# Transformer block: attention result carried channel-major through DRAM in place of TensorE transposes, with new orders and a new memory layout

**Profiler page.** The page is one execution under the profiler, slowest core; times in us unless marked ns, Lnnn a source line. Parts: engine busy times, 40 slices in busy tenths (PEclk is TensorE's granted clock), DMA queues, the critical chain, the costliest instruction groups (busy, mean ns, idle before and its releaser), DMA issues. The chain is left out here.

```text
span 2039.5 us, 71012 instructions
## 1 busy us (share of the span) xinstructions
PE 1926.4 (94%) x27904; PEld 1575.7 (77%) x27904; DVE 1511.4 (74%) x2913; ACT 1406.0 (69%) x2343; POOL 741.6 (36%) x910
## 2 busy tenths in 40 slices
PE   5789999999999999999999999999999999999985
PEld 3458888777878877888777788787788887778775
DVE  4687777787777778778777777777777777876731
ACT  1457767777776777776677777677777677776763
POOL 3113333334333334433343433333433333343343
PEclk7799999999999999999999999999999999999997
DMA  5333434433333433333343333343334344333200
GB/s 144 74 70 80 89 77 86 85 76 82 81 81 79 93 79 80 79 81 81 82 85 80 79 77 81 80 94 78 77 77 86 76 87 85 78 81 69 56 28 17
DMA packets 132815, 160.60 MB, mean 79 GB/s; under 512 B 29408, under 2 KB 82400, under 8 KB 132576
## 3 DMA queue, kind: packets, MB, share of 16 engines
q1 hardware_dynamic: 130544, 154.13, 35.7%
q10 hardware_dynamic: 2032, 2.69, 0.4%
HBM read 38.21 MB, written 17.83 MB: 27 GB/s over the span
## 5 line engine op out<-in xcount | busy, mean ns | idle before, releaser
L817 DVE TENSOR_REDUCE max_bias<-p_pair 128x4 f32<-128x1024 f32 (+1 forms) x640 | 772.8, 1222 | 262.0 <-PE p_pair L571 139.8
L742 ACT ACTIVATE probs<-p_pair 128x1024 f32<-128x1024 f32 x640 | 634.8, 1026 | 208.4 <-PE p_pair L568 127.6
L964 POOL TENSOR_TENSOR h_lo<-h_f,h_hi 128x512 fp32r<-128x512 f32 x256 | 329.7, 1288 | 507.5 <-ACT h_hi L774 507.5
L571 PE MATMUL p_pair<-stack 49*128 49x256 f32 (+1 forms) x3072 | 319.6, 306 | 39.5 <-DVE max_bias L817 22.7
L774 ACT ACTIVATE h_f<-p_pair,b_s 128x256 f32<-128x256 f32 x512 | 248.8, 486 | 133.1 <-PE p_pair L598 133.1
L571 PEld LDWEIGHTS p_pair<-stack 49*128 49x128 f32 (+1 forms) x3072 | 226.9, 188 | 126.7 <-DVE max_bias L817 59.8
L598 PE MATMUL p_pair<-w_hi,h_hi 64*128 64x256 f32 x2048 | 309.4, 279 | 5.0 <-ACT h_hi L774 2.5
L598 PE MATMUL p_pair<-x_hi,w_hi 64*128 64x256 f32 (+1 forms) x2560 | 302.1, 306 | 9.6 <-DVE x_lo L827 5.2
L598 PE MATMUL p_pair<-w_hi,h_lo 64*128 64x256 f32 x2048 | 305.7, 275 | 0.0
L598 PE MATMUL p_pair<-w_lo,h_hi 64*128 64x256 f32 x2048 | 305.5, 275 | 0.0
L598 PE MATMUL p_pair<-x_hi,w_lo 64*128 64x256 f32 (+1 forms) x2560 | 297.7, 302 | 0.0
(11 more groups left out here) (81 smaller groups left out, 2792.9 us busy)
## 6 DMA issues: line engine op xcount, KB each, us to landing
stack<-qk SPq DMA_DIRECT2D x1536, 64.0 KB, 2.3
xr<-x SPq DMA_DIRECT2D x32, 512.0 KB, 4.2
out<-yf SPq DMA_DIRECT2D x64, 256.0 KB, 2.2
xa<-x SPq DMA_DIRECT2D x31, 512.0 KB, 3.8
shift_rows<-max_t SPq DMA_DIRECT2D x128, 8.0 KB, 1.4
stack<-shift_rows SPq DMA_DIRECT2D x128, 8.0 KB
probs<-w_qkv_t SPq DMA_DIRECT2D x2, 384.0 KB, 5.5
ya<-w ACTq DMA_DIRECT2D x1, 512.0 KB, 8.2
```

The source lines that it names most:

```text
L571: last = nc.tensor.matmul(dst[:, j, col:col + HALF].rearrange("p (a n) -> p a n", a=2), stack[r, stationary, at, kb * P:(kb + 1) * P], two ...
L742: nc.scalar.activation(probs[:, prob_slot(quad, c), :, :], banks("scores", n)[:, :, :], ACT.Exp, scale=SCALE).then_inc(exp_done, 1)
L817: nc.vector.tensor_reduce(dst, src, axis=AX.X, op=ALU.max, negate=True).then_inc(red_done, 1)
L964: nc.gpsimd.tensor_tensor(h_parts[1][:, m:m + 2, :], h_f[:, n % 2, :, :], h_parts[0][:, m:m + 2, :].bitcast(F32), ALU.subtract).then_inc(h ...
```

**Starting point.**

| | us |
|---|---|
| median of 3 runs | 2045.79 |
| lowest and highest | 2036.53, 2051.53 |
| the profiled execution, its own time | 2041.29 |
| its span in the trace | 2039.5 |
| PE matmul busy | 1926.4 (94%) |
| PE weight load busy | 1575.7 (77%) |
| DVE busy | 1511.4 (74%) |
| ACT busy | 1406.0 (69%) |
| POOL busy | 741.6 (36%) |
| DMA bytes moved | 160.60 MB, 79 GB/s |
| mean granted TensorE clock | 0.978 of 2.4 GHz |

**Task.**

```python
def _L0_attn_ref(x, w_qkv, b_qkv, w_out, b_out):   # x: (32, 512, 256) f32, 16 heads of 16
    bi = jnp.arange(L) // 128
    is_global = bi % 24 == 0
    allowed = (bi[:, None] == bi[None, :]) | is_global[:, None] | is_global[None, :]
    mask = jnp.where(allowed, 0.0, -jnp.inf)
    qkv = x @ w_qkv.T + b_qkv
    ...
    scores = jnp.einsum('bhqd,bhkd->bhqk', q * scale, k) + mask
    attn = jax.nn.softmax(scores, axis=-1)
    out = jnp.einsum('bhqk,bhkd->bhqd', attn, v)
    out = out.transpose(0, 2, 1, 3).reshape(B, L, D)
    return out @ w_out.T + b_out

def _L0_ffn_ref(hidden_states, W1, b1, W2, b2):     # 256 -> 1024 -> 256
    h = jax.nn.relu(jnp.einsum('bsh,hi->bsi', hidden_states, W1) + b1)
    return jnp.einsum('bsi,ih->bsh', h, W2) + b2

x = x + _layernorm(_L0_attn_ref(_layernorm(x), L0_attn_w_qkv, L0_attn_b_qkv, L0_attn_w_out, L0_attn_b_out))
x = x + _layernorm(_L0_ffn_ref(_layernorm(x), L0_ffn_W1, L0_ffn_b1, L0_ffn_W2, L0_ffn_b2))
return x
```

**Patch.**

1. The jobs o_t and o2 of PE go away. ACT still copies each quad's product to o_t, now in two buffers. SyncE stores it as 32 rows a head to DRAM (store_o), with the rows of sums going by another transfer to den_q. It loads the 16 channels of 8 heads back with channels on partitions (load_o, into o_ch, which shares its memory with ya). DVE takes reciprocals of den_q (inverse); they go to DRAM and come back broadcast over 16 partitions (store_inv, load_inv). DVE multiplies in SBUF (normal_o), and ACT and DVE split the product into its parts in two halves (o2_hi, o2_lo). The rows of the output projection's weights are permuted on the host to the new order of channels.
2. The orders of all engines are new, and so are the PSUM pairs.
3. The tiles are declared in another order, with paddings, so that their offsets in a partition's memory change; the two planes of stack are 64 bytes further apart than a whole number of 128 bytes.
4. In the first sequence (b == 0) PE also does products of zeros ahead of some jobs (keep_busy).

```diff
+
 ORDER = {
     "PE": [
-        ("scores_max", 16, -2, 2), ("qk", 1, -1, 3), ("scores", 6, -2, 0), ("pv", 0, -2, 1),
-        ("scores", 7, -2, 0), ("scores_max", 17, -2, 3), ("f1", 4, -4, 2), ("scores", 8, -2, 0),
...
+        ("f1", 7, -4, 3), ("scores_max", 1, -1, 2), ("qk", 3, -1, 1), ("scores_max", 2, -1, 0),
+        ("pv", 1, -2, 2), ("scores", 12, -2, 1), ("scores_max", 3, -1, 3), ("f2", 2, -4, 0),
...
     "SP": [
-        ("load_stack", 3, -2), ("load_stack", 4, -2), ("store_row", 0, -2), ("store", 0, -5),
-        ("load_row", 0, -2), ("load_stack", 5, -2), ("load_stack", 6, -2), ("load_xr", 0, -3),
-        ("store_row", 1, -2), ("load_stack", 7, -2), ("load_xa", 0, 0), ("load_row", 1, -2),
-        ("store_row", 2, -2), ("load_row", 2, -2), ("load_stack", 0, -1), ("load_stack", 1, -1),
-        ("load_stack", 2, -1), ("store", 1, -5), ("store_row", 3, -2), ("load_row", 3, -2),
+        ("store_row", 3, -3), ("load_stack", 3, -2), ("load_row", 3, -3), ("store_o", 0, -3),
+        ("store_o", 1, -3), ("load_stack", 4, -2), ("store_row", 0, -2), ("store", 0, -5), ("store_inv", 0, -3),
+        ("store_o", 2, -3), ("load_row", 0, -2), ("load_stack", 5, -2), ("store_o", 3, -3), ("load_inv", 0, -3),
+        ("load_o", 0, -3), ("store_row", 1, -2), ("store_inv", 1, -3), ("load_o", 1, -3), ("load_inv", 1, -3),
+        ("load_stack", 6, -2), ("load_stack", 7, -2), ("load_row", 1, -2), ("load_xa", 0, 0),
+        ("load_xr", 0, -3), ("store_row", 2, -2), ("load_stack", 0, -1), ("load_row", 2, -2),
+        ("load_stack", 1, -1), ("load_stack", 2, -1), ("store", 1, -5),
...
 CROSSED = ("op", "f1", "f2", "qk", "v")
-LIN_UNITS = ("max_t", "o_t", "o2", "op", "x2", "f1", "f2", "x1", "qk", "v")
-
-PRODUCTS = {"max_t": 4, "o_t": 4, "o2": 1, "op": 1, "x2": 1, "f1": 4, "f2": 2, "x1": 1, "qk": 2, "v": 1}
-READ = {"scores_max": 20, "scores": 20, "max_t": 4, "pv": 4, "o_t": 4, "o2": 1, "op": 1, "x2": 1, "f1": 8, "f2": 2,
+LIN_UNITS = ("max_t", "op", "x2", "f1", "f2", "x1", "qk", "v")
+
+PRODUCTS = {"max_t": 4, "op": 1, "x2": 1, "f1": 4, "f2": 2, "x1": 1, "qk": 2, "v": 1}
+READ = {"scores_max": 20, "scores": 20, "max_t": 4, "pv": 4, "op": 1, "x2": 1, "f1": 8, "f2": 2,
         "x1": 1, "qk": 4, "v": 1}
+
+IDLE = {"x1": 16, "qk": 4, "scores_max": 5}
...
         w_hi, w_lo = sb("w_hi", [P, WCOLS], F32R), sb("w_lo", [P, WCOLS], F32R)
         w_parts = (w_hi, w_lo)
         ident = sb("ident", [P, P])
+
+        stacks = sb("stacks", [P, 2, PAIRS * L + 16], F32R)
+        stack = stacks[:, :, 0:PAIRS * L].rearrange("p a (n l) -> p a n l", l=L)
...
+        ya = sb("ya", [P, KB, D])
+        o_ch = ya[:, :, :].rearrange("p (c a) n -> p c (a n)", c=KD)
+        inv_b = sb("inv_b", [P, KD, L])
+        DT = QUADS * L // P
+        den_q, inv_q = sb("den_q", [P, KD, 2, DT]), sb("inv_q", [P, KD, 2, DT])
+        o_rows = nc.dram_tensor("o_rows", [KD, H // 2, 32, L], F32, kind="Internal").ap()
+        inv_rows = nc.dram_tensor("inv_rows", [KD, H // 2, L], F32, kind="Internal").ap()
         bqk_s, b1_s = sb("bqk_s", [P, 4]), sb("b1_s", [P, KF])
-        b2_s = sb("b2_s", [P, D])
-        minus_half, eps = sb("minus_half", [P, KB]), sb("eps", [P, KB])
         xa = sb("xa", [P, KB, D])
         x1_t = [sb(f"x1_{n}", [P, KD, L], F32R) for n in ("hi", "lo")]
-
-
-        qk = sb("qk", [P, 2, 4, L], F32R)
...
-        stack = sb("stack", [P, 2, PAIRS, L], F32R)
-
-        max_bias = sb("max_bias", [P, 2, 4 * KB + D])
+        o_t = sb("o_t", [P, 2, L])
+        o2_t = [sb(f"o2_{n}", [P, KD, L], F32R) for n in ("hi", "lo")]
+        xr = sb("xr", [P, KB, D])
...
+        max_bias = sb("max_bias", [P, 2, 8 * KB + D])
...
-        o_t = sb("o_t", [P, L])
-        den = sb("den", [P, 2, 2 * KB])
-        o_n = sb("o_n", [P, KB, D])
...
+        zeros = sb("zeros", [P, P])
...
                     eng.wait_ge(s, min(b * per + k, NB * per))
             else:
                 eng.wait_ge(s, b * per + k)
+
+        def count(eng, b, per, k):
+
+            return b * per + k if isinstance(b, int) else eng.to_reg(b * per + k)
+
+        def reached(eng, s, value):
+            if not isinstance(value, int) or value > 0:
+                eng.wait_ge(s, value)
 
 
         free = {"scores_max": red_done, "scores": exp_done, "pv": ot_done, **ev}
@@ -542,6 +577,38 @@
                     wait(sp, row_out, b, 16 * QUADS, 16 * (n + 1))
                     sp.dma_start(stack[at, 0, 2 * n:2 * n + 2, :].bitcast(F32),
                                  shift[n % 2].rearrange("(s j k) n -> j s (k n)", s=2, j=2)).then_inc(row_in[n % 2], 16)
+                elif what == "store_o":
+                    rows_free, den_free = count(sp, b, 16, 0), count(sp, b, KD, n // 2 + 1 - KD)
+                    wait(sp, ot_done, b, QUADS, n + 1)
+                    reached(sp, o_in[n // 2], rows_free)
+                    reached(sp, inv_done, den_free)
+                    heads = slice(4 * (n % 2), 4 * (n % 2) + 4)
+                    sp.dma_start(den_q[:, n // 2, n % 2, :],
+                                 o_t[HD:P:32, n % 2, :].rearrange("h (m t) -> h m t", t=DT)).then_inc(den_in[n % 2], 16)
+                    sp.dma_start(o_rows[n // 2, heads].rearrange("h c n -> (h c) n"),
+                                 o_t[:, n % 2, :]).then_inc(o_out[n % 2], 16)
+                elif what == "load_o":
+                    other, added = count(sp, b, 32, 16 * (n + 1)), count(sp, b, 2, 0)
+                    wait(sp, o_out[0], b, 32, 16 * (n + 1))
+                    reached(sp, o_out[1], other)
+                    if first(b, n):
+                        sp.wait_ge(lo_rest, 2)
+                    reached(sp, x1_done, added)
+                    sp.dma_start(o_ch[:, n, :], o_rows[n, :, 0:HD, :].rearrange("h c n -> c h n")).then_inc(o_in[n], 16)
+                elif what == "store_inv":
+                    rows_free = count(sp, b, 16, 0)
+                    wait(sp, inv_done, b, KD, n + 1)
+                    reached(sp, inv_in[n], rows_free)
+                    sp.dma_start(inv_rows[n].rearrange("(j h) (m t) -> (h m) j t", j=2, t=DT),
+                                 inv_q[:, n, :, :]).then_inc(inv_out[n], 16)
+                elif what == "load_inv":
+                    read = count(sp, b, KD, n + 1 - KD)
+                    wait(sp, inv_out[n], b, 16, 16)
+                    if first(b, n):
+                        sp.wait_ge(lo_rest, 3)
+                    reached(sp, on_done, read)
+                    sp.dma_start(inv_b[:, n, :],
+                                 inv_rows[n].unsqueeze(0).broadcast_to([HD, H // 2, L])).then_inc(inv_in[n], 16)
                 elif what == "load_xr":
                     wait(sp, mm["x2"], b - 1, 1, 1)
                     sp.dma_start(xr[:, :, :], x_t[b]).then_inc(xr_in, 16)
@@ -600,6 +667,13 @@
                                                     stop=part == 1 and m == addends - 1, skip_group_check=True)
                 return last
 
+            pe.wait_ge(zeros_set, 1)
+
+            def keep_busy(dst, times):
+
+                for _ in range(times):
+                    nc.tensor.matmul(dst[:, 0, 0:P], zeros[:, :], zeros[:, :], start=True, stop=True)
+
             def job(what, n, b):
                 dst = banks(what, n)
                 if opens(what, n):
@@ -608,6 +682,8 @@
                         wait(pe, free[before[0]], before[2], READ[before[0]], reads(*before[:2]))
                 else:
                     wait(pe, first_part[what], b, PRODUCTS[what], n // 2 + 1)
+                if isinstance(b, int) and b == 0:
+                    keep_busy(dst, IDLE.get(what, 0) if opens(what, n) and (what != "scores_max" or n % CH < 2) else 0)
                 if what == "scores_max":
                     quad, c = n // CH, n % CH
                     if c < 2:
@@ -651,12 +727,6 @@
                 elif what == "x2":
                     wait(pe, norm_done["ln2"], b, 2, 2)
                     last = transposed(dst, lambda r, m: xr[r, m % KB, m // KB * P:(m // KB + 1) * P], KD * KB)
-                elif what == "o2":
-                    wait(pe, ev["o_t"], b, QUADS, QUADS)
-                    last = transposed(dst, lambda r, m: o_n[r, m % KB, m // KB * P:(m // KB + 1) * P], KD * KB)
-                elif what == "o_t":
-                    wait(pe, ot_done, b, QUADS, n + 1)
-                    last = transposed(dst, lambda r, m: o_t[r, m * P:(m + 1) * P], KB)
                 if what in LIN_UNITS and what not in CROSSED:
                     last.then_inc(mm[what], 1)
                     return
@@ -701,7 +771,7 @@
                     elif what == "op":
                         if first(b, n):
                             pe.wait_ge(lo_rest, 1)
-                        wait(pe, ev["o2"], b, 1, 1)
+                        wait(pe, ev["o2"], b, KD, KD)
                     elif what == "f1":
                         if first(b, n):
                             pe.wait_ge(lo_rest, 3)
@@ -743,11 +813,16 @@
```

(142 more changed lines are left out.)

355 lines of the change are left out of this document (152 added, 203 removed), and 20 rows, old and new, of tables (LAST, ORDER).

**Effect.** Change in run time: -0.39%.

The changed kernel takes 2035.95 us (median of 19 runs, 2030.22 to 2049.51), the kernel before 2043.78 us in the same comparison (19 runs). The ratio is 0.9961, 95% interval 0.9948 to 0.9975: about 8 us faster where 71 were forecast. The profiled execution took 2037.54 us, its span is 2035.8 us.

What follows compares the result with a forecast made beforehand. The prediction took TensorE to bound the kernel. From 2046 us it subtracted 45 for transposes, 8 for idle time, 8 for the early clock and 10 for the layout, giving 1975 us, range 1925 to 2020.

Steps and rivals of the forecast that it cites:

- a nearly always busy TensorE turns every microsecond taken from it into time: TensorE's stream, busy 245.06 us in a steady 250, bounds the kernel; what leaves its stream leaves the time.
- the transposes: o_t and o2 jobs on TensorE: removing them saves 1.42 us a sequence, 45 us over 32 sequences.
- the idle time: TensorE's idle time in the steady stretch, 5 us in 250: fewer units and new orders win back 8 us.
- the products of zeros: First 120 us, at clocks of 0.71 and 0.86: zero products raise TensorE's clock and save 8 us.
- the memory layout: New tile offsets in memory: allowed 10 us saved, between 0 and 40, with no row giving a price.
- counter-case: SyncE's queue: two round trips a sequence delay stack loads, costing 147 us, time about 2120; slower by over 1% given 0.07.

**Why the prediction was wrong.**

**Direction right, size wrong, by the step that a nearly always busy TensorE turns every microsecond taken from it into time.** The prediction read 245 busy us in 250 as a full stream, priced the transposes at 1.42 us a sequence (45 us in all) and took all of it. The price was not too high: from start to start the transposing jobs held TensorE for 1.86 us a sequence, some 0.45 us of it waiting behind one of them. But only about 0.5 us a sequence reached the turn, that is one pass of the loop, which does one sequence's work: 26 turns took 1551.3 us after and 1565.4 before. The rest came back as longer intervals in the jobs scores, f1, f2, qk, v, op and pv.

**The main cause: the kernel before already held TensorE up in stops that busy time hides, and nearly all time taken from it came back as waiting.** TensorE's matmuls overlap. One lasts 0.28 us and the next pair starts 0.11 us later, so a stop of up to 0.17 us leaves no idle time in the rows. Counted from start to start, by estimate some 5.9 us of a turn of 60.2 were waiting already (the estimate gives each kind of job the cost that a fifth of its runs undercut), though the windows show 5 us idle in 250, 1.2 a turn. With the transposes of the kernel before cut from 48 to 10 a sequence and nothing else touched, the time rose from 2046.1 to 2072.5 us. At one of the five places the next job began 0.68 us after the transposes began, with eight of them or with two, as it waited for DVE's maxima; at the four others it began earlier by 0.88 us a turn in all, and the time went into waits further down. Turns without a fall of the clock took 59.8 us at best, mostly 60.0 before, where 1.12 us had been taken out. With DVE's and ACT's reads of the transposed results cut as well they stayed at 59.8, in eleven turns. So even with the route nearly free on every engine, the old order gives 0.2 us a turn. TensorE's rows name DVE's maxima and ACT's exponentials as what it waits for; no run made these cheaper, so what exactly sets the 59.8 us stays open. The rest of the gain of a turn, to 59.35 us, came with the new orders and pairs of banks and the units gone from them; which of these gave it was not separated.

**The clock was left out of the loop.** The prediction looked at it only in the first 120 us, as the loop shows 0.99 to 1.00 before. The same cut of transposes brought the granted clock of the loop down to 0.97, from the upper level, 2.4 GHz, to the lower, 1.2 GHz, once in nearly every turn (24 falls, two before), beside the fourth pv job, behind waits of 0.17 and 0.41 us with little work between them. The two falls of the kernel before came at the same place, behind waits of 0.17 and 0.23 us. A turn with a fall took about 1.5 us more. The Trainium skill, "TensorE: Matmul & The Clock Gate", section "A second HAM failure mode: psum-queue depth-cycling", tells of a kernel in which frequent small pauses between groups of matmuls, with cycling through PSUM, made the clock go up and down. The trace agrees, as the longest idle time that the rows show just ahead of the falls is 0.42 us; that these pauses are the cause was not tried by itself. The changed kernel, with none of these transposes but with new orders, had only four falls in the loop, each at a v job behind waits of 0.31, 0.18 and 0.35 to 0.37 us. That the new orders are what spares it the others is likely, but no run had the new kernel's work in the old order.

**Filling and draining were not in the sum.** Start to the fourth pv job of sequence 2 took 5.8 us longer, the end behind the last one 4.3 us longer: 10 us against 14 gained in the loop. The start took 3.4 us more with small transfers, not less, so the traffic does not explain it; without the products of zeros it took 4.2 us less, 210.3 instead of 214.5, in one trace. For the end no part is assigned.

**The smaller terms.** For the idle time 8 us were counted as gain (5 us in 250 make 40 over the span, not the 35 that were written, which leaves the term as it is); by starts it grew, from 5.9 to 6.7 us a turn. For the products of zeros 8 us; they raised the clock of the first 60 us from 0.72 to 0.86, and without them the time was the same (0.9946 of before, 0.9961 with them, intervals overlapping). For the memory layout 10 us; with the old offsets the time was the same (0.9942, its interval overlapping too).

**The transfers were held to be hidden, and were not.** Bandwidth did suffice, at a DMA share of 0.51. But with the large transfers of the route cut to an eighth of their bytes the kernel took 2022.7 us, 0.8% less. DVE had stood 41.1 us ahead of the multiplication by the reciprocals, then 11.0, and SyncE 57.2 and then 23.7 us for the stored reciprocals. That is about 0.3 us a turn without a fall of the clock, not the 4.6 of the forecast's counter-case, and it did not come that way: the counter-case had the round trips hold up the loads of stack, for which TensorE waited 9.0 us in all before and 7.4 after. What came late was the multiplication on DVE, and with it the maxima behind it: the TensorE jobs beside it took 4.31 us a turn, and 3.96 with the small transfers.

**What to carry to other kernels.**

Before pricing work taken from a pipelined engine, look at what stands behind it, next and further down the order: where a job there waits for another engine, the work taken out turns into waiting. Measure fullness by distances between starts, not by busy time, which hid here all stops of up to 0.17 us. And when work leaves TensorE between two waits, check the granted clock in the loop: here the bare removal made the kernel 1.2% slower.
